# A group-norm and shift-blur kernel: one paired store is split, and one reciprocal moves up by a column tap

**Profiler page.** One profiled execution on the slowest core, in us unless ns is written; L12 is line 12 of the kernel. 1 busy time (PEld: TensorE's weight loads), 2 busy tenths in 40 slices (PEclk: granted clock), 3 DMA queues, 4 the chain that ended last, 5 costly groups with the idle time before them and its releaser, 6 DMA issues.

```text
span 150.9 us, 961 instructions; the slowest of 8 cores (149.6 to 150.9 us)
## 1 busy us (share of the span) xinstructions
PE 51.1 (34%) x274; PEld 33.4 (22%) x274; DVE 114.7 (76%) x195; ACT 87.8 (58%) x76; POOL 0.2 (0%) x4
## 2 busy tenths in 40 slices
PE   0000003200420240699998026999542520000000
PEld 0000003200420230644445025555232420000000
DVE  5003895899989989649999999999999669994000
ACT  0303970499969999699999949859900346000000
POOL 0000000000000000000000000000000000000000
PEclk9999999999999999999999655599975555555555
DMA  3999999999999999999999999999697999896986
GB/s 111 328 280 282 328 347 326 343 343 343 330 352 347 321 334 334 347 350 339 343 386 426 347 334 343 347 356 356 287 417 274 369 343 402 287 408 287 417 304 252
DMA packets 2889, 50.45 MB, mean 334 GB/s; under 512 B 321, under 2 KB 322, under 8 KB 322
## 3 DMA queue, kind: packets, MB, share of 16 engines
q1 hardware_dynamic: 2880, 50.37, 95.5%
q10 hardware_dynamic: 2, 0.00, 0.0%
HBM read 25.21 MB, written 25.17 MB: 334 GB/s over the span
## 4 chain that ended last, share of the span: by engine, by line
DVE 50%; DMA 26%; issue 7%; ACT 3%; PE 3%; SPq 2%; DVEq 0%
DMA tiles<-x 26%; DVE tiles L773 16%; DVE tiles L769 9%; DVE pieces L653 6%; DVE work L746 6%; DVE work L752 5%; ACT work L490 2%; SPq L325 2%; DVE rowblur_ps L752 2%; DVE rowblur_ps L746 2%; PE nmean_ps L362 1%; PE var_ps L362 1%; PE var_ps L355 1%; DVE scale L692 1%; ACT shift L473 1%
## 5 line engine op out<-in xcount | busy, mean ns | idle before, releaser
L460 ACT ACTIVATE unread<-tiles,nmean_i 128x4096 fp8e4<-128x4096 f32 x8 | 29.6, 3705 | 0.2
L453 ACT ACTIVATE unread<-tiles 128x4096 fp8e4<-128x4096 f32 x8 | 28.8, 3606 | 0.2
L773 DVE SCALAR_TENSOR_TENSOR tiles<-work,ratio,tiles 128x1568 f32<-128x1568 f32 (+11 forms) x18 | 20.5, 1136 | 0.6
L653 DVE BATCH_NORM_STATS2 pieces<-tiles 128x6 f32<-128x512 f32 x32 | 19.5, 678 | 0.5 <-DMA tiles<-x 0.5
L773 DVE SCALAR_TENSOR_TENSOR tiles<-rowblur_ps,ratio,tiles 128x1472 f32<-128x1472 f32 (+8 forms) x11 | 17.6, 1611 | 0.1
L362 PE MATMUL nmean_ps<-nmean_i,mask 128*64 128x1 f32 x100 | 8.2, 223 | 25.7 <-issue 25.7
L490 ACT ACTIVATE work<-tiles,shift,scale 128x1024 f32<-128x1024 f32 (+4 forms) x15 | 16.6, 1125 | 0.4
L746 DVE SCALAR_TENSOR_TENSOR work<-work,ratio 128x1568 f32<-128x1568 f32 (+5 forms) x9 | 10.4, 1160 | 4.7 <-ACT work L490 4.3
L362 PEld LDWEIGHTS nmean_ps<-nmean_i,mask 128*64 128x64 f32 x100 | 7.6, 182 | 26.6 <-issue 26.5
L399 PE MATMUL rowblur_ps<-work,diagonal 128*128 128x512 f32 (+1 forms) x24 | 13.2, 635 | 0.4 <-DVE tiles L773 0.4
L401 PE MATMUL rowblur_ps<-work,diagonal 128*128 128x504 f32 (+1 forms) x24 | 12.3, 596 | 0.0
(11 more groups left out here) (50 smaller groups left out, 51.9 us busy)
## 6 DMA issues: line engine op xcount, KB each, us to landing
tiles<-x SPq DMA_DIRECT2D x11, 2048.0 KB, 39.7
out<-tiles SPq DMA_DIRECT2D x4, 4096.0 KB, 14.3
out<-tiles SPq DMA_DIRECT2D x4, 2048.0 KB, 11.8
tiles<-x SPq DMA_DIRECT2D x1, 2088.0 KB, 10.5
work<-plan_row ACTq DMA_DIRECT2D x1, 0.6 KB
```

Of the source, the lines that this page charges most:

```text
L453: nc.scalar.activation(unread[:], tiles[:, slot(t), :], ACT.Identity, scale=-1.0 / HW, accum_out=nmean_i[:, t:t + 1], saturate=False).then ...
L460: nc.scalar.activation(unread[:], tiles[:, slot(t), :], ACT.Square, bias=nmean_i[:, t:t + 1], accum_out=m2_i[:, t:t + 1], saturate=False). ...
L653: nc.vector.bn_stats(pieces[:, i, :], pieces_of(t)[:, i, :]).then_inc(pieces_done, 1)
L773: ins = nc.vector.scalar_tensor_tensor(y, b, ratio[:, (tap + 1) // 2, 2 * t + 1:2 * t + 2], y, ALU.mult, ALU.add)
```

**Timings so far.**

| what | value |
|---|---|
| time, median of 3 runs | 152.81 us (152.64 to 152.94) |
| profiled execution: time | 152.79 us |
| profiled execution: span of its slowest core | 150.9 us |
| spans of the 8 cores | 149.6 to 150.9 us |
| VectorE (DVE) busy | 114.7 us, 76% |
| ScalarE (ACT) busy | 87.8 us, 58% |
| TensorE (PE) busy | 51.1 us, 34% |
| HBM read and written | 25.21 MB and 25.17 MB, 334 GB/s over the span |
| mean granted TensorE clock | 0.82 to 0.83 on all cores |

**Task.**

```python
x: (32, 384, 64, 64) float32; 48 positions of 8 channels, 32 groups of 12 channels
def _gn(v, G=32, eps=1e-5):
    g = v.reshape(B_, G, C_ // G, H_, W_)
    m = jnp.mean(g, axis=(2, 3, 4), keepdims=True)
    s = jnp.var(g, axis=(2, 3, 4), keepdims=True)
    return ((g - m) / jnp.sqrt(s + eps)).reshape(v.shape)
def _L0_conv_ref(inp, offset):
    off_round = jnp.round(offset)
    out = _displace(inp, off_round)     # whole-pixel shift of each position, zeros from outside
    frac = offset - off_round
    dx, dy = field_x + frac_x, field_y + frac_y
    kern = jnp.exp(-(dx * dx + dy * dy) / (2.0 * SIGMA ** 2))      # 3x3, one for each position
    kern = kern / jnp.sum(kern)
    return depthwise_conv(out, kern, padding=1)
out = x + _L0_conv_ref(_gn(x), offset)
```

**Change tried.** The pair of tiles 7 and 8 is stored by two stores of 2048 KB each, one behind each tile, in place of one of 4096 KB behind both. The reciprocal of tile 10 stands behind step 3 of tile 9's blur (its second column tap) in place of behind step 4 (its third).

```diff
-STORES = [[0, 1], [4], [2], [3], [7, 8], [5], [9, 10], [6, 11]]
+STORES = [[0, 1], [4], [2], [3], [7], [8], [5], [9, 10], [6, 11]]
...
                 finish(9)
-                blur(9, {4: [(finish, 10)]})
+                blur(9, {3: [(finish, 10)]})
                 blur(10, {2: [(finish, 6)]})
                 blur(6, {0: [(finish, 11)]})
                 blur(11)
```

**Outcome.** About level: a run takes 0.42% more time than it did.

The changed kernel takes 153.43 us (median of 22 runs, 152.35 to 154.61) against 152.71 us for the kernel before (22 runs on the same chips): ratio 1.0042, interval 1.0026 to 1.0058. It is slower by 0.4%; 152.35 us and "faster" had been forecast.

What follows compares the result with a forecast made beforehand. The prediction took the end to be VectorE's end plus one large store, if earlier stores are out of the way. 152.81 - 0.45 for the reciprocal, nothing more from the split in the likeliest case: 152.35 us, range 151.7 to 152.95.

Steps and rivals of the forecast that it cites:

- VectorE's end plus one store of 4 MB: End of the kernel: VectorE's last tap at 137.7 us of 150.9, then a 12.5 us wait for the last store.
- The moved reciprocal and VectorE: VectorE before tile 10's row tap: shift and normalise start one tap sooner, about 0.5 us less of 1.21 us idle.
- the 0.45 us carried through to the end: Last store, tiles 6 and 11: issued about 0.45 us earlier, and the kernel's time falls by as much, 152.81 - 0.45.
- The split and the filled hole: DMA queue, 107.0 to 108.5 us: tile 7's 2 MB fill the hole, 1.5 to 2 us of transfer, relieving later stores.
- The 0 to 0.5 us that the prediction allowed for this: DMA gain from the split counted at the end: 0 to 0.5 us, nothing in the likeliest case; last store waits for VectorE.
- The rival that the prediction named: Last 4 MB into a drained queue takes 14.7 us in place of 12.9, giving 154.1 us; slower had chance 0.13.

**Why the prediction was wrong.**

**What bounds the kernel.** The prediction took the end to be VectorE's end plus one store of 4 MB. On the chip the end is that of the slowest of 16 DMA engines on the slowest core. In the kernel before these engines start on the last store only 0.63 us after they are done with the one before it (mean of engines and cores), so half a microsecond decides whether VectorE or the transfers hold it up.

**The moved reciprocal and VectorE: right.** The idle time before tile 10's row tap fell from 1.21 to 0.76 us, and from the issue of the store that waits for tile 8 to that of the last store 29.28 us passed in place of 29.74, mean of the cores, with the whole change, and 29.23 with the reciprocal moved alone. The forecast 0.45 us was gained up to this point.

**The step that failed: the 0.45 us carried through to the end.** The prediction said "Sum: 152.81 - 0.45" (152.36, written as 152.35), which takes the last store's time, 12.9 us on the core that it read, as fixed. With the reciprocal moved alone the last store took 14.1 us from issue to landing in place of 13.2, and the kernel 153.22 us in place of 152.45, ratio 1.0044. This is the main cause of the measured outcome: the half of the change that was to bring the gain brings the loss. The split of the store alone took 152.41 us against 152.45 (ratio 1.0008, interval 0.9992 to 1.0024).

**Why an earlier issue lands later.** The traces show two things, both with the pauses of the DMA engines. Before, the engines stood still for 0.52 us before the store of tiles 9 and 10 and 0.63 us before the last one. In these pauses the one engine that was 0.9 us behind the 15 others (15th part of the store of tiles 7 and 8 at 120.9 us, last at 121.8) caught up, and the last store's 15th and 16th parts landed together, at 150.1 us. With both stores issued half a microsecond earlier the pauses shrank to 0.07 and 0.25 us, and the last engine landed 0.6 us behind the 15th, at 150.6 us. (It was 1.2 us behind at tiles 7 and 8 in that execution, so some 0.3 us of this was there beforehand; in a kernel with the reciprocal as early, where that lag was 0.8 us, 0.4 us were left at the end.) The second thing is the other 15 engines: they landed only 0.1 to 0.3 us earlier than before, not half a microsecond. A row (the 32 KB of one partition, a single transfer) took 1.46 and 1.45 us in the last two stores in place of 1.42 and 1.41, mean of all engines, which over the 16 rows of an engine is 0.66 us. Of the 1.0 us that the last store took longer, the lag is thus about 0.5 and the longer rows 0.3.

That the pause matters was tried directly: with the reciprocal still early and only the store of tiles 9 and 10 put off by 1.04 us, the kernel took 152.77 us against 152.41, ratio 1.0017 in place of 1.0044, the two intervals just touching. An added delay gave back about 0.4 us. It took away the lag and shortened the rows of that store (from 1.46 to 1.38 us), so how much each of the two is worth stays open, and so does the reason for the longer rows.

The Trainium skill, "DMA: Bandwidth & Descriptors", section "Why a DMA increments its semaphore by 16 and not by 1", says that a transfer runs on up to 16 engines that finish independently, and that only the full count means that all has landed. The traces agree: the 16 parts of the last store were 0.4 us apart before, 1.1 us with the reciprocal moved.

**The split and the filled hole: right in place, wrong in worth.** Tile 7's 2 MB do fill the hole at 107 us: tile 5's store has its first part at 124.4 us in place of 125.8, mean of the cores. Its last part comes at 127.1 in place of 127.2. The early engines gained 1.4 us, the late one 0.1, and it is the late one that counts. The 0 to 0.5 us that the prediction allowed for this came out as nothing that can be measured, neither on its own (1.0008) nor beside the early reciprocal (1.0044 without the split, 1.0042 and 1.0039 with it): the two halves add up to the whole within their intervals. With the split kept and tile 7's store held until tile 8 was done the ratio was 1.0074; that this is more than with one store of both tiles is unexplained, and hardly beyond the intervals.

**The whole change: a wider scatter of cores.** In its profiled execution cores 0, 1, 3 and 5 kept a pause of 0.47 us or more before the store of tiles 9 and 10, and their last store took 12.5 to 12.9 us. Cores 2, 4, 6 and 7 had none, and it took 13.4 to 14.3 us. On two of these, 2 and 7, one engine landed 0.4 and 0.5 us behind the others; on 4 and 6 no single engine stood out (15th and 16th part 0.02 to 0.03 us apart), and on 6 the rows were long (1.46 us; 1.35 to 1.37 on cores 0, 1 and 3). So in the whole change the lag of one engine is not the only loss. In a second timing the mean core was as fast as before over 12 runs (150.01 us of span against 150.00), but the slowest of each run was at 151.22 against 150.66, and the metric is the slowest. When the store of 9 and 10 was put off in the whole change, the last store then had to queue (pause 0.01 us), its rows took 1.47 us in place of 1.40, and the ratio stayed at 1.0036. So the loss of the whole change is traced to the moved reciprocal by the two halves; how it comes about there is read from the traces, and no run took it away.

**The rival that the prediction named** had the right side and the wrong reason. It feared that a store into a drained queue takes longer, 14.7 us, as the pair 7 and 8 did. The runs show the reverse: with 1.00 us of pause before it the last store took 12.7 us (split alone), and with 0.25 us 14.1 us. The 14.7 us of tiles 7 and 8 on the core that the prediction read held the lag of one engine, 1.2 us, its 15th part having landed after 13.5. A cost of the empty queue doesn't show: mean of the cores, the first row started 0.80 us after the issue and a row took 1.40 us, as in the last store (0.81 and 1.41).

**What to carry to other kernels.**

When transfers run at 90% and more up to the end, read the last store's time as a quantity that depends on how the engines stood when it was issued, and ask what the slowest of the 16 engines does; the mean DMA share and the mean landing can both improve while the end gets later. A short pause of the queue before a large store may be worth more than the same time given to an earlier issue (here an added delay gave back 0.4 us in one kernel and nothing in another), so an earlier producer is to be tested by itself before it is counted. On eight cores look at the slowest core of each run beside the mean: in 12 runs of the whole change the mean stood still and the slowest moved by 0.56 us.

**What the runs showed of the hardware.**

- An instruction fetch of 16,384 bytes ran on one of the 16 DMA engines that carry the kernel's data, as far as one core's records could be followed. In the kernel before it took 0.9 to 1.8 us by core, and one engine was then about 0.9 us behind, mean of the cores; on the core whose fetch fell in the hole at 107 us none was (0.01 us). The Trainium skill, "Runtime: NRT & Kernel Launch", section "Instruction fetch mechanics", says that engines fetch their instructions in blocks of 16 KiB through DMA; the size in the trace agrees. In the kernel with the moved reciprocal the lag was still 0.6 us at the last store, 30 us and more after the fetch.
- The 16 engines' rows of 32 KB took 1.37 us each, mean of the cores, with pauses of 0.77 and 1.00 us before the last two stores (split alone), and 1.46 us with a pause of 0.07 us (reciprocal alone, store of tiles 9 and 10): 16 x 32,768 bytes in those times are 383 and 359 GB/s. In the kernel with the early reciprocal and only that store put off it was 1.38 us behind a pause of 1.24 us and 1.46 us behind one of 0.03 us. The Trainium skill, "HBM Reference", section "Specifications (TRN2)", gives about 358 GB/s for each core of a pair that streams; the stores without a pause lie near it, those with pauses above. Why the pauses go with the higher rate was not tried.
- From the issue to the first row of the last store 0.80 to 0.82 us passed, mean of the cores, in each of the eight profiled executions whose engines paused before it (by 0.19 us and more).
